# Maxima turned in another PSUM bank, a thinner mask product, and the residual taken off VectorE

## The diff under test

The turned maxima are written to columns 256 to 383 of bank 7, not to bank 6; the projections in bank 6 no longer wait for the ScalarE copy of the maxima, and the weighting does. The output projection is copied out of bank 7 by ScalarE (`keep_y`), behind the last exponential of the step, and GpSimd adds it to `x` (`residual`), behind the masks of the step. Units 2 and 3 of the maxima are one reduction over blocks of 128 keys in place of two, and a small one (`join_blocks`) joins three of the four results. The row statistics go from the end of a step to its middle. The mask product's left factor picks one row each, and its second half covers 64 keys in place of 128.

```diff
         pass_bf = sb("pass_bf", [P, 2 * P], BF16, a_ctx)
-        fall_bf = sb("fall_bf", [P, 2 * P], BF16, a_ctx)
+        fall_bf = sb("fall_bf", [P, P], BF16, a_ctx)
         hiT = sb("hiT", [P, 2, S], F32R, a_ctx)
...
         kst = [sb(f"kst{n}", [P, 4, S], F32R, a_ctx) for n in range(3)]
-        smax = [sb(f"smax{n}", [P, 2, 2, TB], F32, a_ctx) for n in range(2)]
+        smax = [sb(f"smax{n}", [P, 2, 2, 3 + TB], F32, a_ctx) for n in range(2)]
         m_neg = sb("m_neg", [P, 2, 16], F32R, a_ctx)
...
         rden = sb("rden", [P, H], F32, a_ctx)
+        yt = sb("yt", [P, D], F32, a_ctx)
         ot = sb("ot", [P, H, HD], F32, a_ctx)
...
             "var", "sd", "rstd", "xn", "bo", "xt_ps", "xt_hi", "xt_lo", "qk_ps", "hi", "lo", "v_ps", "v_sb", "mem",
-            "ones_in", "masks", "s1", "mx", "m_hi", "mt_ps", "mt_sb", "s2", "p", "causal", "av", "ot_in",
-            "o_ps", "o_sb", "oc_ps", "oc_hi", "oc_lo", "y", "done")}
+            "ones_in", "masks", "s1", "mx", "joined", "m_hi", "mt_ps", "mt_sb", "s2", "p", "causal", "av", "ot_in",
+            "o_ps", "o_sb", "oc_ps", "oc_hi", "oc_lo", "y", "y_sb", "done")}
...
                 nc.gpsimd.tensor_tensor(x[:, i, :], x[:, i, :], bo[:], ALU.add).then_inc(s["bo"], 1)
+                pool.wait_ge(s["bo"], i + 1)
...
                                         ALU.subtract, ALU.mult).then_inc(s["xn"], 1)
+
+            def residual(i):
+                pool.wait_ge(s["y_sb"], i + 1)
+                nc.gpsimd.tensor_tensor(x[:, i, :], yt[:], x[:, i, :], ALU.add).then_inc(s["done"], 1)
...
                         causal(step, u)
+                if 0 <= step - 4 < NT:
+                    residual(step - 4)
                 if TB <= step + 8 < NT:
...
                     act.wait_ge(s["m_in"][g % 2], 64 * (g // 2))
-                nc.scalar.activation(mT[g % 2][:], banks[0:32, 6, 0:P], ACT.Copy).then_inc(s["mt_sb"], 1)
+                nc.scalar.activation(mT[g % 2][:], banks[0:32, 7, D:D + P], ACT.Copy).then_inc(s["mt_sb"], 1)
...
                     .then_inc(s["oc_hi"], 1)
+
+            def keep_y(i):
+                act.wait_ge(s["y"], i + 1)
+                if i >= 1:
+                    act.wait_ge(s["done"], i)
+                nc.scalar.activation(yt[:], banks[:, 7, 0:D], ACT.Copy).then_inc(s["y_sb"], 1)
...
                     exponentials(step, 4)
+                if 0 <= step - 4 < NT:
+                    keep_y(step - 4)
                 if step == NG + 3:
...
                         pe.wait_ge(s["lo"], 2 * ((step + 4) // 2) + 1)
-                elif 0 <= step + 1 < NG:
-                    pe.wait_ge(s["mt_sb"], step + 2)
                 elif step > STEPS[0]:
...
                 pe.wait_ge(s["m_hi"], 2 * g + 2)
-                last = min(g - 2, NG - 6)
-                a_side_left(last)
-                if last < g - 2:
-                    pe.wait_ge(s["mt_sb"], g)
-                pe.matmul(banks[0:32, 6, 0:P], m_neg[:].rearrange("p a b -> p (a b)"), id_r[:],
+                if g >= 6:
+                    pe.wait_ge(s["y_sb"], g - 5)
+                elif g >= 3:
+                    pe.wait_ge(s["ot_in"], g - 2)
+                pe.matmul(banks[0:32, 7, D:D + P], m_neg[:].rearrange("p a b -> p (a b)"), id_r[:],
                           start=True, stop=True).then_inc(s["mt_ps"], 1)
...
                         rows = slice(64 * odd, 64 * odd + 64)
-                        w = slice(half * P, half * P + P)
+                        keys = slice(64 * half, P)
+                        fall = fall_bf[rows, 0:P - 64 * half]
                         if u < 2:
-                            dst, fall = o[:, odd, 3 * P:4 * P], fall_bf[rows, w]
+                            dst = o[:, odd, 3 * P + 64 * half:4 * P]
                         else:
                             blocks = o[:, odd, :].rearrange("p (c q) -> p c q", q=P)
-                            dst = blocks[:, 2:4, :] if u < 4 else blocks[:, 1:4:2, :]
-                            fall = fall_bf[rows, w].unsqueeze(1).to_broadcast([64, 2, P])
-                        mm = pe.matmul(dst, pass_bf[rows, w], fall, start=False, stop=True, skip_group_check=True)
+                            dst = blocks[:, 2:4, keys] if u < 4 else blocks[:, 1:4:2, keys]
+                            fall = fall.unsqueeze(1).to_broadcast([64, 2, P - 64 * half])
+                        mm = pe.matmul(dst, pass_bf[rows, half * P:half * P + P], fall, start=False, stop=True,
+                                       skip_group_check=True)
                 mm.then_inc(s["s1"], 1)
...
                 pe.wait_ge(s["causal"], 8 * (g + 1))
+                pe.wait_ge(s["mt_sb"], min(g + 3, NG))
                 if g % 4 == 0:
...
                 if g >= 4:
-                    pe.wait_ge(s["done"], g - 3)
+                    pe.wait_ge(s["y_sb"], g - 3)
                 elif g >= 1:
...
                 if i + 4 > NG:
-                    pe.wait_ge(s["done"], i)
+                    pe.wait_ge(s["y_sb"], i)
                 for g in range(4):
...
                 if u < 2:
-                    nc.vector.tensor_reduce(m[:, :, u, 3], o, X, ALU.max).then_inc(s["mx"], 1)
+                    dst = m[:, :, u, 6]
                 elif u < 4:
-                    nc.vector.tensor_reduce(m[:, :, u - 2, 2], o[:, :, 0:3 * P], X, ALU.max)
-                    nc.vector.tensor_reduce(m[:, :, u - 2, 0], o[:, :, 3 * P:4 * P], X, ALU.max).then_inc(s["mx"], 1)
+                    dst, o = m[:, :, u - 2, 0:4], o.rearrange("p o (c k) -> p o c k", k=P)
                 else:
-                    nc.vector.tensor_reduce(m[:, :, :, 1], o.rearrange("p o (a k) -> p o a k", a=2), X, ALU.max)\
-                        .then_inc(s["mx"], 1)
+                    dst, o = m[:, :, :, 4], o.rearrange("p o (a k) -> p o a k", a=2)
+                nc.vector.tensor_reduce(dst, o, X, ALU.max).then_inc(s["mx"], 1)
+
+            def join_blocks(g):
+
+                dve.wait_ge(s["mx"], ROW_UNITS * g + 4)
+                m = smax[g % 2]
+                nc.vector.tensor_reduce(m[:, :, :, 5], m[:, :, :, 0:3], X, ALU.max).then_inc(s["joined"], 1)
...
                     dve.wait_ge(s["mt_ps"], g)
-                m = smax[g % 2][:].rearrange("p o a j -> p (o a j)")
-                nc.vector.tensor_scalar(m_neg[:, 0, :], m, -1.0, None, ALU.mult).then_inc(s["m_hi"], 1)
+                dve.wait_ge(s["joined"], g + 1)
+                m = smax[g % 2][:].rearrange("p o a j -> p (o a) j")[:, :, 3:3 + TB]
+                hi, lo = (m_neg[:, n, :].rearrange("p (r j) -> p r j", j=TB) for n in range(2))
+                nc.vector.tensor_scalar(hi, m, -1.0, None, ALU.mult).then_inc(s["m_hi"], 1)
                 dve.wait_ge(s["m_hi"], 2 * g + 1)
-                nc.vector.scalar_tensor_tensor(m_neg[:, 1, :], m, -1.0, m_neg[:, 0, :].bitcast(F32),
-                                               ALU.mult, ALU.subtract).then_inc(s["m_hi"], 1)
+                nc.vector.scalar_tensor_tensor(lo, m, -1.0, hi.bitcast(F32), ALU.mult, ALU.subtract)\
+                    .then_inc(s["m_hi"], 1)
...
-            def residual(i):
-                dve.wait_ge(s["y"], i + 1)
-                dve.wait_ge(s["bo"], i + 1)
-                nc.vector.tensor_tensor(x[:, i, :], banks[:, 7, 0:D], x[:, i, :], ALU.add).then_inc(s["done"], 1)
-
             def row_stats(i):
...
             nc.vector.tensor_copy(pass_bf[:], oT[0][:, 0, 0:2 * P]).then_inc(s["masks"], 1)
-            nc.vector.tensor_copy(fall_bf[:], oT[0][:, 0, 2 * P:4 * P]).then_inc(s["masks"], 1)
+            nc.vector.tensor_copy(fall_bf[:], oT[0][:, 0, 2 * P:3 * P]).then_inc(s["masks"], 1)
             combine(FS[0], TB, TB + 2, True)
...
                     maximum(step + 2, 1)
-                if 0 <= step - 5 < NT:
-                    residual(step - 5)
                 if step == -4:
...
                     divide(step - 4)
+                if 0 <= step - 6 < NT:
+                    row_stats(step - 6)
                 if step == -4:
...
                 if 0 <= step + 2 < NG:
+                    join_blocks(step + 2)
                     maximum(step + 2, 4)
                     put_maxima(step + 2)
-                if 0 <= step - 6 < NT:
-                    row_stats(step - 6)
                 if step == NG + 3:
                     norm_factors(FS[1], 0, NT - 2, 1)
-            residual(NT - 1)
             row_stats(NT - 2)
...
     r = np.arange(P)
-    last = np.concatenate([64 * half + r[:, None] % 64 + np.zeros((1, P)) for half in range(2)], axis=1)
-    at = np.tile(r, 2)[None, :]
-    return np.concatenate([at <= last, np.where(at > last, -BIG, 0.0)], axis=1).astype(np.float32)
+    query = r[:, None] % 64
+    rows = np.concatenate([r[None, :] == query + 64 * half for half in range(2)], axis=1)
+    fall = np.where(r[None, :] > query, -BIG, 0.0)
+    return np.concatenate([rows, fall, np.zeros((P, P))], axis=1).astype(np.float32)
```

## The computation

```python
# x: (4, 512, 256), 16 heads of size 16
x = x + 0.5 * ffn(layernorm(x))          # shared expert + top 2 of 8 experts
x = x + attn(layernorm(x))
x = x + 0.5 * ffn(layernorm(x))

def attn(x):
    kqv = (x @ Wqkv + bqkv).reshape(b, s, 3, 16, 16)
    q, k, v = kqv[:, :, 0], kqv[:, :, 1], kqv[:, :, 2]
    scores = einsum('bsnh,btnh->bnst', k, q) / 4
    scores = triu(scores) + -10000.0 * tril(ones, k=-1)
    attn = softmax(scores, axis=2)
    out = einsum('bnkq,bknh->bqnh', attn, v).reshape(b, s, 256)
    return out @ Wo + bo
```

## The kernel as it stood

| what | value |
|---|---|
| median of three runs | 696.92 us |
| the profiled execution | 699.92 us, span 698.1 us |
| mean granted TensorE clock | 0.872 of full |
| busy: TensorE matmul / VectorE / ScalarE / GpSimd | 536.8 / 414.5 / 261.5 / 234.8 us |
| TensorE and VectorE busy in 380 to 400 us | 17.45 and 15.61 of 20 us |
| the same in 420 to 440 us | 14.75 and 13.60 of 20 us |
| the same in 440 to 460 us | 17.14 and 7.74 of 20 us |

### Its profile

One profiled execution on the slowest core, in us unless ns is written; L12 is line 12 of the kernel. 1 busy time (PEld: TensorE's weight loads), 2 busy tenths in 40 slices (PEclk: granted clock), 3 DMA queues, 4 the chain that ended last, 5 costly groups with the idle time before them and its releaser, 6 DMA issues.

```text
span 698.1 us, 11324 instructions
## 1 busy us (share of the span) xinstructions
PE 536.8 (77%) x3970; PEld 435.9 (62%) x3970; DVE 414.5 (59%) x854; ACT 261.5 (37%) x416; POOL 234.8 (34%) x318
## 2 busy tenths in 40 slices
PE   1889959999804568979988988775598994999940
PEld 0589859999802446545655655443377984999940
DVE  5577745555646775466677656523648662565537
ACT  2743423333401024455465354451454541333310
POOL 0226742444421313233333223230014770344430
PEclk9999998999955675898999999886599995999985
DMA  6673866666171675174165270000203555344229
GB/s 217 189 224 119 253 143 175 205 200 208 62 254 59 77 92 78 22 88 73 22 93 70 27 93 2 3 1 0 71 1 95 171 175 111 107 126 127 90 92 330
DMA packets 63678, 79.26 MB, mean 114 GB/s; under 512 B 16396, under 2 KB 50124, under 8 KB 63628
## 3 DMA queue, kind: packets, MB, share of 16 engines
q1 hardware_dynamic: 56812, 59.89, 38.2%
q0 software_dynamic: 6816, 18.69, 7.4%
HBM read 34.27 MB, written 31.34 MB: 94 GB/s over the span
## 4 chain that ended last, share of the span: by engine, by line
PE 37%; DVE 13%; issue 6%; POOL 5%; ACT 4%; DMA 4%; SPq 2%; DVEq 0%; POOLq 0%; ACTq 0%
PE banks L317 7%; PE banks L826 7%; PE banks L319 6%; PE banks L318 6%; POOL sorted_x L499 4%; PE banks L808 3%; DVE x L1230 2%; PE banks L1004 1%; PE banks L779 1%; DVE x L1236 1%; DVE smax L1107 1%; ACT prob L549 1%; PE banks L1022 1%; PE banks L837 1%; DMA kst<-hiT 1%
## 5 line engine op out<-in xcount | busy, mean ns | idle before, releaser
L506 POOL DMA_INDIRECT token_y<-ys,goal x78 | 74.8, 958 | 120.5 <-DVE ys L1417 108.9
L549 ACT ACTIVATE prob<-banks 128x1024 f32<-128x1024 f32 x80 | 80.3, 1027 | 34.7 <-PE banks L808 34.2
L499 POOL DMA_INDIRECT sorted_x<-xn,slot x64 | 65.6, 1026 | 26.1 <-issue 18.9
L317 PE MATMUL banks<-eh,exh 128*128 x156 | 55.5, 356 | 0.0
L826 PE MATMUL banks<-prob,v 128*32 128x128 f32 (+3 forms) x512 | 47.3, 520 | 9.6 <-DVE x L1136 9.5
L1104 DVE TENSOR_REDUCE smax<-banks 128x2 f32<-128x768 f32 x32 | 30.6, 955 | 39.4 <-PE banks L792 39.3
L450 POOL TENSOR_SCALAR_AFFINE_SELECT prob<-prob 128x256 f32<-128x256 f32 x96 | 36.8, 407 | 49.7 <-ACT prob L549 49.7
L318 PE MATMUL banks<-el,exh 128*128 x156 | 52.1, 334 | 0.0
L319 PE MATMUL banks<-eh,exl 128*128 x156 | 52.0, 334 | 0.0
L808 PE MATMUL banks<-qst,kst 50*128 50x512 f32 (+3 forms) x256 | 41.2, 382 | 10.0 <-DVE smax L1105 8.3
L317 PE MATMUL banks<-eh,ehh 128*128 x156 | 44.2, 283 | 4.3 <-DVE ehl L1410 4.3
(11 more groups left out here) (176 smaller groups left out, 1454.3 us busy)
## 6 DMA issues: line engine op xcount, KB each, us to landing
stage<-sorted_x SPq DMA_DIRECT2D x40, 256.0 KB, 3.0
stage<-w_exp SPq DMA_DIRECT2D x16, 608.0 KB, 4.8
sorted_x<-blank SPq DMA_DIRECT2D x1, 5160.0 KB, 22.3
sorted_x<-blank SPq DMA_DIRECT2D x4, 1290.0 KB, 7.6
prob<-token_y SPq DMA_DIRECT2D x8, 512.0 KB, 7.4
qst<-hiT SPq DMA_DIRECT2D x32, 128.0 KB, 4.1
kst<-hiT SPq DMA_DIRECT2D x32, 128.0 KB, 5.4
eh<-token_y SPq DMA_DIRECT2D x8, 512.0 KB, 7.4
```

The lines of the kernel that those rows point to most:

```text
L317: pe.matmul(out_ap, xhi, whi, start=first, stop=False)
L499: pool.indirect_dma_start(out=sorted_x[f], out_offset=bass.IndirectOffsetOnAxis(ap=slot[:, i:i + 1], axis=0), in_=xn[:, i, :], in_offset=N ...
L506: pool.indirect_dma_start(out=token_y, out_offset=bass.IndirectOffsetOnAxis(ap=goal[:, 2 * p + c:2 * p + c + 1], axis=0), in_=ys[p % 2][:, ...
L549: nc.scalar.activation(prob_all[:, (ROW_UNITS * g + u) % NPR, :, :], pair_of("score", g, u), ACT.Exp, scale=HD ** -0.5).then_inc(s["p"], 1)
```

## A guess before measuring

Handovers between TensorE and VectorE, neither full, were taken to set the attention step. Gains of 9.5 + 5.1 + 3, about 18 us, less about 3 and 1, left 14 us: 683 us, range 673 to 694 us.

## Measured

Run time went down by 3.4%.

The changed kernel takes 675.05 us (median of four runs, 672.14 to 676.1) against 698.09 us for the kernel before, run beside it: ratio 0.9664, 95% interval 0.962 to 0.9709. That is 23 us (22 us from the 696.92 us that the forecast started from), well over the 14 us forecast; the time lies inside the range of 673 to 694 us.

A forecast was written before the change was run, and what follows sets the result against it.

The forecast's parts named there:

- The weighting's wait for the residual: Attention steps: TensorE's waits for VectorE to add the projection would go, 9.5 us in seven steps.
- The projections' wait for the copy of the maxima: Attention steps: waits of the projections in bank 6 for ScalarE's copy would go, 5.1 us.
- the danger: Projection copy holding ScalarE and weighting's new wait add about 1 us in each of 16 steps; about 703 us; slower 0.06.
- The thinner mask product: Mask product in attention steps loses a quarter of its columns: estimated 0.2 us a step, 3 us in all.
- VectorE's relief: Attention steps: residual leaves VectorE and two reductions become one, about 0.6 us less a step, most of it not needed.
- the longer handover behind the last tile: Behind the last tile, a ScalarE copy and GpSimd addition replace one 0.41 us addition: about 1 us taken off the gain.
- the first deduction: Attention: a TensorE that runs ahead meets VectorE's maxima and the exponentials sooner: about 3 us taken off the gain.

## Afterwards

### Why the prediction had the direction right and the size too small

**The main cause.** The 23 us come from two handovers that no longer stop TensorE, and from their being changed together. One is the residual: the weighting, which multiplies the exponentials by v, waited until VectorE had added the output projection out of the bank that both use. The other is the turned maxima: the projections of the next batch waited in another bank until ScalarE had copied the maxima out. Against about 697 us, the residual's new route alone (ScalarE copies the projection out, GpSimd adds it) gave 686.1 us, the maxima in the output bank alone 708.2 us, and the two together, with nothing else of the change, 675.1 us, which is the changed kernel's time (675.05 us). The bank costs 11 us by itself and gains 9 to 11 us once the residual is off VectorE. The reason is in the waits: the turned maxima share the bank with the output projection, so they can be written only when that has been read. With the addition on VectorE, behind two maxima of 1.2 us each, TensorE waited 24.1 us at the turning; with the ScalarE copy it did not wait there for the bank.

Over the attention, from its first turned input to the last weighting, the two together took 25.5 us off the traced execution (259.6 to 234.1 us; the traced execution before was 3 us above its median). TensorE's idle time gave 10.8 us of that (55.8 to 45.0) and its busy time 14.7 us (203.8 to 189.1), for the same products. So over half of the gain is in a place for which the prediction had no term. Much of it goes with a higher granted clock (0.87 to 0.97 from the first to the fifth weighting, 0.90 to 0.97 from the tenth to the last); 3.4 us of it, ahead of the first weighting at 0.62 in both kernels, stays unexplained.

That the bank must be free before TensorE comes for it is shown; that ScalarE and GpSimd are needed for it is not. No run places VectorE's addition ahead of the two maxima, or keeps the old bank for the last steps alone.

The Trainium skill, "PSUM — Partial Sum Buffer", on bank collisions, says that two engines must not be in one bank and quadrant of partitions at once, even on other columns. No run here shows a collision, since the kernels order these accesses by waits.

**The weighting's wait for the residual, put at 9.5 us.** The mechanism was right; the size was low. The route alone gave some 12 us (ratio 0.9822, interval 0.9764 to 0.9881, which is 8 to 16 us). The term counted only the idle time. Behind waits of 2.3 to 2.6 us the weighting itself had run at 0.60 to 0.68 of the full clock and taken 3.79, 3.44 and 3.34 us in place of 2.36: 3.5 us more in three steps. With products of no use put into those waits, and nothing else changed, the three weightings took 2.36 us in the one execution that was traced. Over the last seventy microseconds of the attention, the route took 13.3 us away, 5.3 us of it less busy time of TensorE.

**The projections' wait for the copy of the maxima, put at 5.1 us.** This term was the most mis-sized, at about half. On top of the residual's route the bank gave about 9 us by the ratios (0.9822 to 0.9694) and 10.5 us by the attention's stretches in the two traces. Most of it fell in the first steps of the attention (6.9 us from the first to the fifth weighting), where the waits are no longer than elsewhere but the clock was low: 0.88 granted without the bank's move, 0.97 with it, and 5.0 us less busy time of TensorE (45.9 to 40.9) for the same products. The size there is not steady: the same stretch came out 5.4 us shorter than with the route alone in the changed kernel (53.4 to 48.0 us), and 3.0 us shorter than before with the bank alone (53.5 to 50.5 us). No run parts the clock from the waits in these steps, so that the clock is what made the term too small is argued, not shown. The waits of the input's turning in that bank (1.6 us) had been left out as well. The new wait of the weighting for the maxima, named as the danger, is real but stands in few steps: 0.5 to 0.8 us of idle in four late ones, where no projection fills it, and 3.3 us from the tenth weighting to the last. The danger had been put at 1 us in each of 16 steps. It is too small to turn the sum.

**The thinner mask product, put at 3 us.** It gave nothing that can be measured: the kernel with only this and VectorE's other savings took 696.75 us (ratio 1.0044, interval 0.9993 to 1.0095), and the changed kernel and the one without these parts differ by 0.1 us in their medians. The product itself is barely shorter. On the chain of steps, at the full clock, the four mask products of a unit that were 256 columns wide, before and in the changed kernel:

```profile
416.99 0.24 PE banks L792 x4
```

```profile
400.52 0.20 PE banks L807 x4
```

Three such units in a step make about 0.1 us, an estimate from these two rows and half of the 0.2 us that the prediction put. And TensorE then waits longer for the maxima ahead of the scores, 12.0 in place of 9.4 us.

**VectorE's relief, put at 0.6 us a step and mostly not needed.** That little of it counts was right, but the 0.6 us was itself too much. The two reductions of 0.956 and 0.417 us overlap. From the timelines of the kernel before and of the changed one:

```profile
389.18 0.96 DVE L1104 TENSOR_REDUCE smax<-banks 128x2 f32<-128x768 f32 x1 [2.52 <-PE banks L792]
390.06 0.42 DVE L1105 TENSOR_REDUCE smax<-banks 128x2 f32<-128x256 f32 x1
390.39 0.25 DVE L1124 RECIPROCAL rden<-banks 128x16 f32<-128x16 f32 x1
```

```profile
389.00 1.23 DVE L1124 TENSOR_REDUCE smax<-banks 128x8 f32<-128x1024 f32 x1 [1.68 <-PE banks L807]
390.14 0.25 DVE L1148 RECIPROCAL rden<-banks 128x16 f32<-128x16 f32 x1
...
394.12 0.16 DVE L1130 TENSOR_REDUCE smax<-smax 128x4 f32<-128x12 f32 x1
394.19 1.22 DVE L1124 TENSOR_REDUCE smax<-banks 128x4 f32<-128x1024 f32 x1
```

The first of the pair starts at 389.18, the next operation at 390.39: 1.21 us for both, not 1.37. In the changed kernel the single reduction starts at 389.00 and the next operation at 390.14, 1.14 us. So the joined reduction saves 0.07 us twice a step, and the joining one costs about 0.07 us (starts at 394.12 and 394.19). With the 0.41 us of the residual, VectorE sheds about 0.5 us a step.

**The tail and the deductions.** About 4 us was taken off, 3 us of it for a TensorE that runs into VectorE sooner and 1 us for the longer handover behind the last tile. From the start of the last weighting to the end of the kernel there are 226.7 to 230.8 us in four traces with VectorE's addition and 227.5 to 231.2 us in four with the new route. A longer handover of 1 us can be neither seen nor ruled out. For the first deduction little shows: with the two handovers gone and nothing else changed, TensorE's wait for the maxima ahead of the scores grew by 1.0 us (9.4 to 10.4). In the changed kernel it is 12.5 us, but the larger part of that came with VectorE's joined reduction and the thinner mask product. Both deductions made the forecast smaller, and the lower busy time of TensorE, which no term held, made the gain larger.

### What to carry to other kernels

A wait that goes can be worth its idle time plus what the clock loses behind it: compare the duration of the same products behind a wait and without one before summing. Where two waits share a resource, as a bank here, ask which handover frees it and how early, since one part of a change may cost 11 us alone and gain about as much with the other. Read an engine's saving from start-to-start distances, not from mean durations, and look for the next wait that will take it back.

### What the runs showed of the hardware that was not expected

The clock's dips follow idleness but not by a fixed amount. A weighting behind 2.34 us of waiting took 3.79 us; in the kernel with residual and bank put back, one behind 2.04 us took 2.36 us; and in the kernel before, one took 4.05 us at a clock of 0.59 behind only 0.51 us. In the changed kernel one took 4.33 us with no wait directly ahead of it. What decides in the single case stays open. Single times spread along with the clock: nineteen runs of the kernel before in one session lay between 688.25 us, at a mean granted clock of 0.889, and 705.32 us, at 0.865.
